# Preparing the next chunk of slots between the experts of a pass

## The edit

- The turns of the chain on TensorE, which came after positions 2, 5, 8 and 11 of 12 in a chunk, come after 1, 3, 6 and 10.
- ACT's weighing of a chunk's last 8 slots leaves the chunk itself. It is done one slot after each expert of the pass before, or, where no pass runs, all at once at the end of the chunk before.
- DVE makes one-hot quads 0 to 3 and weighs quads 0 and 1 of the next chunk within the chunk, and does quads 2 and 3 of the weighing and 4 and 5 of the one-hots between the experts of the pass. The logits of the chunk after the next are made at the end of the pass.
- The router's matmuls come after expert 5 and not 6, and one addition of an expert's rows moves accordingly.

```diff
-            def pairs(eng, done, hi, window):
+            def pairs(eng, done, hi, window, beside=None, alone=None):
 
                 lo = eng.snap(done, min_val=0, max_val=NV - 1)
                 with eng.If(lo < (hi >> 1)):
-                    one_pair(eng, done, lo, window)
+                    one_pair(eng, done, lo, window, beside)
+                if alone is not None:
+                    with eng.Else():
+                        alone()
...
-                            if e == 6:
+                            if e == 5:
...
-                            if q % 3 == 2 and not last:
-                                steps[q // 3](c + 1)
+                            if q in (1, 3, 6, 10) and not last:
+                                steps[(1, 3, 6, 10).index(q)](c + 1)
...
+                            if beside is not None:
+                                beside(e)
                             if e == 7:
                                 eng.wait_ge(s_sh, v + 1)
                                 eng.activation(second[:, :, 0], second[:, :, 0], ACT.Exp, bias=zrow[:, 0:1])\
                                    .then_inc(s_ex, 1)
...
+                    def weigh(c, b, n):
+
+                        if n == 0:
+                            eng.wait_ge(s_x3, c + 1)
+                        j = 4 * WV + n
+                        for h in range(H):
+                            ws = eng.activation(G[b][:, j, h * HD:(h + 1) * HD], G[b][:, j, h * HD:(h + 1) * HD],
+                                                ACT.Copy, scale=G[b][:, j, D + h:D + h + 1])
+                        if j % 4 == 3:
+                            ws.then_inc(s_ga, 1)
+
+                    def weigh_all(c, b):
+                        for n in range(C - 4 * WV):
+                            weigh(c, b, n)
...
                     def chunk(c, b, last=False):
...
                         if not last:
                             breaks(c + 1)
 
-                        eng.wait_ge(s_x3, c + 1)
-                        for j in range(4 * WV, C):
-                            for h in range(H):
-                                ws = eng.activation(G[b][:, j, h * HD:(h + 1) * HD], G[b][:, j, h * HD:(h + 1) * HD],
-                                                    ACT.Copy, scale=G[b][:, j, D + h:D + h + 1])
-                            if j % 4 == 3:
-                                ws.then_inc(s_ga, 1)
                         for q in range(CP2):
                             if q > 0:
...
-                            if q == 8:
+                            if q == 6:
                                 rescale(c + 1)
-                            if q == 11:
+                            if q == 10:
                                 weights(c + 1, (b + 1) % DEPTH)
                         copy_cell(c, CP2)
-                        if b != DEPTH - 1:
+                        if last:
                             pairs(eng, done, now & 31, window)
+                        elif b == DEPTH - 1:
+                            weigh_all(c + 1, (b + 1) % DEPTH)
+                        else:
+                            pairs(eng, done, now & 31, window, lambda n: weigh(c + 1, (b + 1) % DEPTH, n),
+                                  lambda: weigh_all(c + 1, (b + 1) % DEPTH))
 
                     breaks(0)
                     rescale(0)
                     weights(0, 0)
+                    weigh_all(0, 0)
                     with eng.Fori(0, TURNS) as i:
                         for b in range(DEPTH):
                             chunk(i * DEPTH + b, b)
...
+                        if beside is not None:
+                            third_quads(*beside)
+                        add(4)
+                        if beside is not None:
+                            last_quads(*beside)
+                        add(5)
 
                         eng.wait_ge(s_lg, v + 1)
...
-                        add(7)
+                        add(6)
...
+                        add(7)
+                        if beside is not None:
+                            next_logits(*beside)
                         assert m[0] == KW, m
 
-                    def chunk(c, b, i, last=False):
-                        ahead = c + 1, (b + 1) % DEPTH, i + (b + 1) // DEPTH
-                        if not last:
-                            logits(*ahead)
-                        places(c, 2)
-                        weigh(c, b, 3)
-                        places(c, 3)
-                        if not last:
-                            row_maxima(*ahead)
-                        places(c, 4)
-                        places(c, 5)
-                        info = eng.value_load(chunk_info[0:1, bass.ds(c, 1)], min_val=0, max_val=2 ** 15 - 1)
-                        if not last:
-                            carries(*ahead)
-                            shifted(*ahead)
-                        if not last:
-                            for q in range(2):
-                                places(c + 1, q)
-                            weigh(c + 1, (b + 1) % DEPTH, 0)
-
+                    def merge(c, b, info):
                         first = nc.s_assert_within(info & 31, 0, NW - 1,
                                                    skip_runtime_bounds_check_because="a window")
                         acc = hacc[:, bass.ds(first + 2, 1), :]
@@ -1536,18 +1544,63 @@
                         eng.wait_ge(s_mg, c * 3 + 5)
                         eng.tensor_tensor(acc, acc, hacc[:, STAGE:STAGE + 1, :], ALU.add).then_inc(s_mg, 1)
                         eng.wait_ge(s_mg, c * 3 + 6)
+
+                    def third_quads(c, b, i):
+                        places(c + 1, 4)
+                        weigh(c + 1, (b + 1) % DEPTH, 2)
+
+                    def last_quads(c, b, i):
+                        places(c + 1, 5)
+                        weigh(c + 1, (b + 1) % DEPTH, 3)
+
+                    def next_logits(c, b, i):
+                        if c + 2 < NC:
+                            logits(c + 2, (b + 2) % DEPTH, i + (b + 2) // DEPTH)
+
+                    def rest(c, b, i):
+                        third_quads(c, b, i)
+                        last_quads(c, b, i)
+                        next_logits(c, b, i)
+
+                    def chunk(c, b, i, last=False):
+                        ahead = c + 1, (b + 1) % DEPTH, i + (b + 1) // DEPTH
+                        info = eng.value_load(chunk_info[0:1, bass.ds(c, 1)], min_val=0, max_val=2 ** 15 - 1)
                         if not last:
-                            for q in range(1, 3):
+                            row_maxima(*ahead)
+                        if b == 0:
+                            for q in range(4, 6):
+                                places(c, q)
+                        if not last:
+                            if b > 0:
+                                places(c + 1, 0)
+                            carries(*ahead)
+                            if b == 0:
+                                places(c + 1, 0)
+                            places(c + 1, 1)
+                            places(c + 1, 2)
+                            shifted(*ahead)
+                            places(c + 1, 3)
+                            for q in range(2):
                                 weigh(c + 1, (b + 1) % DEPTH, q)
-                        if b != DEPTH - 1:
+                        if last:
+                            merge(c, b, info)
                             pairs(eng, done, (info >> 5) & 31, window)
-
-                    for q in range(2):
+                        elif b == DEPTH - 1:
+                            next_logits(c, b, i)
+                            weigh(c + 1, 0, 2)
+                            merge(c, b, info)
+                            weigh(c + 1, 0, 3)
+                        else:
+                            merge(c, b, info)
+                            pairs(eng, done, (info >> 5) & 31, window, (c, b, i), lambda: rest(c, b, i))
+
+                    for q in range(4):
                         places(0, q)
                     for st in steps:
                         st(0, 0, 0)
-                    for q in range(3):
+                    for q in range(WV):
                         weigh(0, 0, q)
+                    logits(1, 1, 0)
                     for i in range(TURNS):
                         for b in range(DEPTH):
                             chunk(i * DEPTH + b, b, i)
```

More of the change, by code:

```diff
@@ L918, in gnn_moe, with one_pair @@
             WV = 4
-            def one_pair(eng, done, v, window):
+            def one_pair(eng, done, v, window, beside=None):
                 with eng.If(v < 1):
-                    window(0, 0, False)
+                    window(0, 0, False, beside)
                     eng.reg_add(done, done, 1)
@@ L926, in one_pair @@
                     v = nc.s_assert_within(v, 1, NV - 1, skip_runtime_bounds_check_because="a later pair")
-                    window(v, v)
```

(17 more changed lines are left out.)

## The computation

```python
x = x + gnn(layernorm(x), conv_weights, attn_l, attn_r, h_bias, src, dst, edge_type_8)
x = x + moe(layernorm(x)[None], router_w, w1, b1, w2, b2)[0]
# gnn
feat_all = jnp.einsum('ni,rhid->rnhd', inputs, conv_weights)
e = jax.nn.leaky_relu(el + er, negative_slope=0.2)
ex = jnp.exp(e - jax.ops.segment_max(e, edge_dst)[edge_dst])
alpha = ex / jax.ops.segment_sum(ex, edge_dst)[edge_dst]
h = jax.ops.segment_sum(alpha[..., None] * feat_src_e, edge_dst) + h_bias
# moe; combine holds the shares of the top 2 of softmax(tokens @ router_w.T)
for e in range(8):
    h = jax.nn.gelu(tokens @ w1[e] + b1[e], approximate=False)
    out = out + combine[:, e:e + 1] * (h @ w2[e] + b2[e])
```

## Baseline

| what | value |
| --- | --- |
| time, median of 3 (lowest to highest) | 1182.69 us (1176.94 to 1183.79) |
| profiled execution, its own time | 1182.12 us |
| span of the profiled execution | 1180.3 us |
| PE busy | 1025.8 us (87%) |
| DVE busy | 785.4 us (67%) |
| ACT busy | 494.0 us (42%) |
| POOL busy | 596.0 us (50%) |
| granted TensorE clock, mean of the span | 0.945 |
| PE, DVE, ACT busy in the 100 us from 680 us | 93.96, 67.50, 46.19 us |
| share of PE in the chain that ended last | 58% |

### Profiler output for the unedited kernel

The page is one execution under the profiler, slowest core; times in us unless marked ns, Lnnn a source line. Parts: engine busy times, 40 slices in busy tenths (PEclk is TensorE's granted clock), DMA queues, the critical chain, the costliest instruction groups (busy, mean ns, idle before and its releaser), DMA issues.

```text
span 1180.3 us, 20772 instructions
## 1 busy us (share of the span) xinstructions
PE 1025.8 (87%) x4654; PEld 752.3 (64%) x4655; DVE 785.4 (67%) x2139; ACT 494.0 (42%) x1472; POOL 596.0 (50%) x610
## 2 busy tenths in 40 slices
PE   7798999996024997999899899989998998999898
PEld 3355455553013685877687687858776886878787
DVE  6947499996057666576766776575767667765552
ACT  5355322222031554345453545353545535353532
POOL 1123000001677777777877577677758776750000
PEclk9899999999566998999899899989999998999999
DMA  8655667674383343344343234333433433380000
GB/s 281 179 176 194 198 234 253 243 258 168 91 262 103 96 121 98 105 115 115 88 121 104 75 94 115 106 83 101 114 92 82 123 99 92 95 99 11 4 11 6
DMA packets 74374, 147.64 MB, mean 125 GB/s; under 512 B 23257, under 2 KB 47999, under 8 KB 70895
## 3 DMA queue, kind: packets, MB, share of 16 engines
q0 software_dynamic: 25664, 71.30, 23.6%
q1 hardware_dynamic: 34127, 42.60, 11.4%
q10 hardware_dynamic: 14432, 31.95, 7.6%
HBM read 105.77 MB, written 40.05 MB: 124 GB/s over the span
## 4 chain that ended last, share of the span: by engine, by line
PE 58%; issue 5%; DVE 4%; POOL 3%; ACT 1%; DMA 1%; DVEq 0%; ACTq 0%; POOLq 0%
PE psh L1033 18%; PE ph L1073 18%; PE py L1087 18%; POOL G_second L957 3%; PE psW L1107 1%; PE psW L1123 1%; DVE xo L1415 1%; DVE G_first L1392 1%; DMA G_second<-node_rows,ir 1%; PE psW L1116 1%; ACT G_second L1259 1%; PE psS L1053 1%; PE psS L1040 0%; DVE elog L1326 0%; DVE eraw L1323 0%
## 5 line engine op out<-in xcount | busy, mean ns | idle before, releaser
L515 PE MATMUL psf<-wsb,xnT 128*128 128x512 f32 x480 | 233.8, 614 | 1.2 <-DMA wsb<-_L_gnn_conv_weights_dram 1.2
L1087 PE MATMUL py<-w2s,hT 128*128 128x256 f32 x960 | 227.8, 380 | 0.0
L1073 PE MATMUL ph<-hacc,w1s 128*128 (+1 forms) x960 | 226.7, 382 | 1.1 <-issue 1.1
L957 POOL DMA_INDIRECT G_third<-node_rows,ir x168 | 195.2, 1162 | 49.9 <-issue 47.9
L1415 DVE SCALAR_TENSOR_TENSOR xo<-py,comb,xo 128x256 f32 (+1 forms) x240 | 105.3, 479 | 171.8 <-PE py L1087 170.0
L1073 PEld LDWEIGHTS ph<-hacc,w1s 128*128 128x128 f32 x960 | 177.9, 190 | 30.2 <-issue 7.2
L1087 PEld LDWEIGHTS py<-w2s,hT 128*128 128x128 f32 x960 | 181.3, 190 | 24.1
L957 POOL DMA_INDIRECT G_second<-node_rows,ir x168 | 171.6, 1021 | 49.4 <-issue 47.4
L957 POOL DMA_INDIRECT G_first<-node_rows,ir x168 | 167.6, 998 | 49.1 <-issue 45.7
L1227 ACT ACTIVATE hT<-ph,b1s 128x256 f32<-128x256 f32 x240 | 100.2, 468 | 219.5 <-PE ph L1073 219.3
L1033 PE MATMUL psh<-G_first,OH 128*128 128x260 f32 x384 | 115.3, 456 | 34.5 <-issue 20.1
(11 more groups left out here) (249 smaller groups left out, 1241.8 us busy)
## 6 DMA issues: line engine op xcount, KB each, us to landing
node_rows<-fsb ACTq DMA_DIRECT2D x24, 1040.0 KB, 4.7
dlb<-slot_targets SPq DMA_DIRECT2D x33, 512.0 KB, 4.2
node_rows<-fsb ACTq DMA_DIRECT2D x5, 1024.0 KB, 6.1
residual_rows<-xt SPq DMA_DIRECT2D x5, 768.0 KB, 4.6
xin<-residual_rows SPq DMA_DIRECT2D x15, 256.0 KB, 3.1
out_dram<-xo SPq DMA_DIRECT2D x14, 256.0 KB
xt<-in_x_dram SPq DMA_DIRECT2D x4, 768.0 KB, 6.3
G_first<-node_rows,ir POOLq DMA_INDIRECT x192
```

The costliest lines, as they stand in the source:

```text
L515: mm = eng.matmul(feature_bank(t, c)[:, :], xnT[:, t % TR, k, :], wsb[:, k, 2 * c:2 * c + 2, :].rearrange("p r d -> p (r d)"), start=(k == ...
L957: eng.indirect_dma_start(G[q // 2][:, q % 2 * HALF + j, :], None, feat_rows, bass.IndirectOffsetOnAxis(ap=ir2[:, q, j:j + 1], axis=0))\
L1073: mm = eng.matmul(ph[e % 2][:, hh * J * P:(hh + 1) * J * P] .rearrange("p (j n) -> p j n", j=J), w1s[:, k, e, hh * P:(hh + 1) * P], hacc[: ...
L1087: mm = eng.matmul(py[e % 2][:, j * D:(j + 1) * D], hT[:, e % 2, hh, j, :], w2s[:, hh, e, :], start=(hh == 0), stop=(hh == KD - 1))
```

## On the chip

Slower: a run takes 1.9% more time than it did.

The kernel after takes 1204.61 us (median) where the kernel before took 1182.12 us in the same comparison: ratio of after to before 1.0191, 95% interval 1.0164 to 1.0219. It is slower by 1.9%. One execution of the kernel after (1813.4 us, at a mean granted clock of 0.55) and one of the ten of a kernel further down, the one with the logits made earlier (2394.4 us), stand far outside all others and are in no ratio.

What follows compares the result with a forecast made beforehand. The prediction took TensorE, busy 93.96 us of 100 in the second stage, to set the time. From 1183 us it took 25 for second and third chunks and added 3 for pass delays: about 1161 us, range 1140 to 1181 us.

Steps and rivals of the forecast that it cites:

- I expect most of 1.8 us back in second and third chunks, about 25 us: Second and third chunks: rows and matrices made in the pass before win back most of 1.8 us in 14 chunks.
- late logits: Second chunks: logits that come late, named as one of three places where some 1.8 us are lost; no separate size.
- the clock: Second chunks: TensorE's clock, named as one of three places where some 1.8 us are lost; no separate size.
- The last slots wait for ACT's weighing: Second chunks: last slots waiting for ACT, one of three places where some 1.8 us are lost; no separate size.
- First chunks, counted as even: Third to first chunk: perhaps 3 us won, set against about 3 us of TensorE stall behind ACT's eight slots.
- Delays inside a pass, 3 us: Passes: DVE and ACT have idle time for 4 and 8 us of added work; 3 us in all for delays.
- The way to the other side: Slower case, about 1213 us: turns slip 5 us in 7 first chunks, 13 passes 1.5 us each; chance 0.08.

## Afterwards

### Why the prediction was wrong

The prediction was 1161 us with a range of 1140 to 1181 us and a chance of 0.08 for slower by over 1%; the kernel took 1204.61 us, 1.9% more than before.

**Main cause.** The first turn of the chain was moved from after 7 slots to after 5, and its input, the next chunk's logits, is not ready then in a chunk that follows a pass. Five slots take 2.2 us; the logits are done 3.7 us after the first slot (3.3 us in the kernel before). TensorE executes in program order, so it stands, with ready slots behind the turn. The new positions put alone into the kernel before made it as slow, 1201.1 us (ratio to the kernel before 1.0185); the kernel after with all turns at their old positions took 1184.2 us (1.0023), with this one turn alone moved back by one position, so by two slots, 1187.0 us (1.0066), and with this one turn alone left early 1199.0 us (1.0155). With the logits made before the addition of expert 6, and all turns at their new places, it took 1177.1 us (0.9964). By these ratios the place of the first turn alone makes two thirds to four fifths of the loss. The Trainium skill (TensorE: Matmul & The Clock Gate, section "The mechanism") calls matmuls strict FIFO, "no reordering"; the trace agrees, with 1.38 us of standing at the turn before a slot whose operands were ready.

**"I expect most of 1.8 us back in second and third chunks, about 25 us": this step failed.** The forecast took it that rows and matrices made in the pass before would win back most of what a second chunk of 14.08 us loses; it gave no time at which the input of the earlier turn would be there, and no cost for such a turn in these chunks. Instead second chunks lost 1.7 us and third ones 0.4 us on average. The 1.8 us were also put down in part to the wrong things: late logits, a wait of the last slots for ACT's weighing, and the clock. In the chunk that was read, the granted clock was 1.00, ACT had weighed its last slot at 727.72 us, 3.7 us before the last slots started, and TensorE stood only 0.07 us ahead of the first turn. What it lost were three pauses that the profile puts to no releaser (0.29 us behind the turn, 0.30 and 0.70 us). With the logits earlier the turn has no wait, and the pause behind it is gone: the second chunks' median is 13.1 us, 1.1 us under the 14.2 us before, and the third ones' 16.3 us, 1.6 us under. So there was a gain in these chunks, somewhat smaller than forecast, but it hung on the logits.

**The last slots wait for ACT's weighing: wrong.** With all eight slots weighed in the pass, the pause ahead of the last slots is still there (0.57 us after, 0.70 us before, at the same slot). It stands where TensorE loads the next chunk's cells into a register; that this load is the reason was not tested. This fits with the kernel after with its old turns, which has the weighing and the matrices moved away and still took 1184.2 us: its first turn waited 0.09 to 0.50 us in the six second chunks behind a pass and had a pause of 0.29 to 0.53 us behind it, much as in the kernel before.

**First chunks, counted as even: the size was off.** A gain of 3 us between a third and a first chunk was set against 3 us in which TensorE stalls behind ACT's block of eight slots. Both were smaller. From the last turn to the next chunk's first slot it took 3.7 us before and 3.8 us after (means of six), with one slot done in it after; the gain is well under 1 us. TensorE waited 0.4 to 1.8 us at the second turn in five of the six first chunks and not at all in one, 1.0 us on average, and paused 0.42 to 0.52 us more behind each wait. Its timeline in the first chunk that starts at 678.86 us:

```profile
686.80 0.24 PE L1049 MATMUL psS<-ident,fw 96*1 96x96 f32 x1 [1.50 <-DVE bw L1353]
686.88 0.24 PE L1050 MATMUL psS<-ident,bw 96*1 96x96 f32 x1
687.54 2.92 PE L1036 MATMUL psh<-G_first,OH 128*128 128x260 f32 x12 [0.42 <-issue]
```

First chunks rose from 16.02 to 17.29 us on average, 7.6 us over six. But the order on ACT is not what decides even there: with ACT's block put behind the copy of the breaks the whole kernel took 1202.6 us, and the third turn then waited 0.3 to 2.95 us for an exponential behind the block; with the old turns, which leave more slots ahead of each link, first chunks were at 16.0 us although the block stood first; and with the new positions alone in the kernel before they were at 16.8 us on average. With the earlier logits, the third chunks and the second ones behind a pass won 17.9 us together, but the first chunks lost 8.1 us and the one second chunk without a pass ahead of it 3.8 us. That is why this kernel ended only 0.4% under the kernel before, and not near the 1161 us of the forecast.

**Delays inside a pass, 3 us: too high.** A pass took 30.4 us against 30.5 us, so the added 4 us on DVE and 8 us on ACT fitted into their idle time.

**The way to the other side** gave 1213 us, near the measured 1204.6 us only by luck: of its 35 us in first chunks the runs showed 7.6, of its 20 us in passes none, and the 25 us that it still took off were not won. That turns slip had the right kind, but it looked for it in the first chunks and behind ACT's block, while more than half of the loss lay in the second ones.

**The clock** was lower in three of the second chunks after, by an estimate from TensorE's busy time some 4 us in all. The kernel before with the new positions had the full clock in all its second chunks behind a pass and was as slow, so the clock is not what made the change lose.

### What to carry to other kernels

When a step of a chain between engines is put among the independent work of an in-order engine, put it where its input is sure to be ready, and reckon that time from the producers' program, back to the last engine that holds it up. Here one step moved 0.9 us ahead, to a time when its input was not ready, cost more than the rest of the change brought. A step whose input comes just in time is no safe place either: seven slots ahead of the turn were only just enough. Moving side work into the idle time of another stage can be free for that stage and still cost, if a small result that the next stage waits for ends up last in its queue; make that result first. And where a forecast names a late input as today's loss, compute when the change delivers it before counting the gain.

### What the runs showed of the hardware

- A first turn that TensorE reaches before its input is ready is followed by a further pause before the next slot that the profile puts to "issue", and its length does not go with that of the wait: 0.29 to 0.66 us behind waits of 0.96 to 1.85 us in the second and third chunks of the kernel after, and 0.29 to 0.61 us in those of the kernel before, where most waits were as short as 0.06 to 0.12 us. With the logits made earlier, in the chunks behind a pass, the turn has no wait and the next slot follows at once (720.63 to 720.74 us). Wait and pause together came to 0.6 us on average for the ten waits before of at most 0.12 us, and to 1.6 us for the fourteen after, so a turn that is late by a tenth of a us already costs a good third of one that is late by a whole us. Between the slots stand register and branch instructions. That they can't be run ahead while the engine waits would fit, but it was only argued.
- From the last turn of a third chunk, through the jump back of the loop, to the first slot, it took 3.0 to 4.6 us, before and after alike; the last third chunk, which does not jump back, took 2.3 us before and after. That the jump makes the difference was not tested.
- The table load on ACT took 1.28 us, with 0.02 us of idle time on either side of it.
